# A three-layer perceiver step on eight cores: the first loads regrouped, the mask's widening shared out, the key parts cut into quarters

## The chip, the cores and the metric

One Trainium2 chip, 8 cores. Every core runs the same program on its own inputs; there is no traffic between them. Cores 0 to 3 compute batch 0, cores 4 to 7 batch 1, and each of the four keeps another 32 of the 128 output columns. The metric is the device time of the slowest core in microseconds, the median over runs.

## The reference, cut to what matters

`x` is (2, 128, 128), the context (2, 2048, 128). Two layers:

```
# layer 0
q, k, v = norm(x) @ Wq + bq, ctx @ Wk + bk, ctx @ Wv + bv
x1 = x + softmax(where(mask_a == 0, -1e9, q k^T / sqrt(128))) v @ Wo + bo       # mask_a: (1, 128, 2048) int32
x2 = x1 + norm(x1) + alpha * (decayed causal linear attention of norm(x1)) @ W_read^T
x3 = x2 + top-2 mixture of 8 experts on norm(x2)
# layer 1
x4 = x3 + 16-head attention of norm(x3) over ctx, mask_b (2, 128, 2048) int32, times fside (2, 128, 2048) behind the softmax
x5 = x4 + one-head causal self attention on norm(x4)
out = x5 + soft mixture of 16 experts x 64 slots on norm(x5)
```

All inputs are float32 or int32.

## The kernel before

Each engine has its program written out by hand, in order, with semaphores between them; nothing is planned automatically. What stands first in an engine's list holds up what stands behind it. Matmuls in float32 take two passes each in the profile.

**Loads (SyncE, lines 246 to 257).** All are issued in one queue at the start: `start` (identity and x, 256 columns), `first` (806 columns: the first layer's weights, the second layer's key weights `wk1`, `select`), then for each half of the 2048 context positions the transposed context `ctx_t` and the first mask `mask0`, then the context in rows `ctx_r`, the slots' embeddings, `second`, `third`, the second mask `mask1` and `g_t`.

**First attention.** x is normalised (`normalise(x[0], 0)`), query and key weights are folded into one 128x128 matrix on TensorE (L887), and the scores are four products of 512 columns (L903). VectorE widens the int32 mask to float (L573) and adds it to the scores while keeping the running minimum (L581), quarter by quarter; from the minimum it makes the row's bias (L591). ScalarE takes the exponentials in quarters (L370); TensorE transposes them (L922), VectorE (L611) or ScalarE (L375) copies them out, and TensorE multiplies them with the context (L929). The sum goes through `t1` (L629) and a last product (L946) into x1 (L633).

**Key parts.** The second layer's keys are needed as three bf16 parts whose sum is the float32 key. `project_keys` (L908) writes the keys into four PSUM banks, each as soon as VectorE has read that quarter's scores. ScalarE rounds the first part of a half (`first_part`, L379); VectorE subtracts it (`without_first`, L599); ScalarE rounds the second part (`second_part`, L383); VectorE subtracts again (`third_part`, L606), in quarters, four in all. SyncE waits for two quarters of a half and stores three parts (L264), waits for all six stores (L265), and reads them back in another layout with each row repeated (L269, L273): heads 0 to 3 first, then heads 4 to 15. Behind these in the same queue come the last stage's weights.

**x1 to x3.** From x1 a linear attention gives x2 (L649) and a mixture of experts x3; VectorE does third parts and the statistics of the slots' embeddings (L626) in its pauses. ScalarE copies the values out of PSUM, widens the second mask (L406) and copies `t0` (L408), for which the product that gives x2 waits (L969).

**Second attention.** For each of 16 heads four score products (L1024), masking on VectorE (L717), exponentials on ScalarE, transposes and products with the values. Head 4 is the first that waits for the second pair of key reads (`keys_in1`, L1015).

`keep_busy(name, bank)` issues matmuls whose results nobody reads; `BUSY` holds how many.

Of the kernel before, what the change touches and what calls it, by code (L numbers as in the profile page):

```python
# [12 lines left out]
ALU = mybir.AluOpType  # L13
ACT = mybir.ActivationFunctionType
# [3 lines left out]
I32 = mybir.dt.int32  # L18
# [31 lines left out]
BUSY = {"loads": 9, "gates": 2, "queries' rows": 5, "query parts": 3, "first exponentials": 2,  # L50
# [32 lines left out]
start_in first_in second_in third_in ctxt_in0 ctxt_in1 ctxr_in mask0_in0 mask0_in1 mask1_in g_in slots_in wg_in wu_in wd_in bd_in  # L83
ones_set own_ready dve_chain pool_chain spread_ready
var_ready rstd_ready xn_ready xnt_psum xnt_ready
fold_src fold_psum fold_ready qp_psum qp_ready row_psum
mask1_ready s0_psum s0_masked s0_args s0_exp pt0_psum pt0_ready pt0_late o0_psum o0_ready y0_psum
# [32 lines left out]
def build(nc, a, out, k_dram):  # L120
    with ExitStack() as ctx:
# [12 lines left out]
        wk_and_bias = first[:, 128:257]  # L134
# [61 lines left out]
        flag, nflag, bias0, m0c, rinv0 = (cols[:, 4 + i:5 + i] for i in range(5))  # L196
        den0_parts, den0 = cols[:, 12:16], cols[:, 17:18]
# [98 lines left out]
        def _(pool):  # L296
# [11 lines left out]

            pool.memset(ones[:, :], 1.0).then_inc(s["ones_set"], 1)  # L309
# [5 lines left out]
            pool.wait_ge(s["first_in"], 16)  # L315
            for tile in range(2):
# [39 lines left out]
        def _(act):  # L356
            act.wait_ge(s["first_in"], 16)
# [5 lines left out]
            act.wait_ge(s["fold_psum"], 3)  # L363
            act.activation(folds[:, 129:385], ps[:, 7, 129:385], ACT.Copy).then_inc(s["fold_ready"], 1)


            act.wait_ge(s["s0_args"], 1)
            for q in range(4):
                row = lg[:, 0, q * 512:(q + 1) * 512]
                act.activation(row, row, ACT.Exp, bias=bias0, scale=nflag, accum_out=den0_parts[:, q:q + 1])\  # L370
                   .then_inc(s["s0_exp"], 1)

            def copy_p0(q):
                act.wait_ge(s["pt0_psum"], q + 1)
                act.activation(p0_t[:, q * 512:(q + 1) * 512], ps[:, P0_BANKS[q], :], ACT.Copy).then_inc(s["pt0_late"], 1)  # L375

            def first_part(half):
                act.wait_ge(s["kp_psum"], 2 * half + 2)
                act.activation(part(0, half), wide(half), ACT.Identity, bias=w["wk1_b"]).then_inc(s["kp_first"], 1)  # L379

            def second_part(half):
                act.wait_ge(s["kp_left"], half + 1)
                act.activation(part(1, half), k_full[:, half, :], ACT.Copy).then_inc(s["kp_second"], 1)  # L383
# [7 lines left out]
            copy_p0(2)  # L391
            first_part(1)
            copy_p0(3)
# [3 lines left out]
            second_part(0)  # L397
# [116 lines left out]
        def _(dve):  # L514
# [29 lines left out]
            def fold_sources():  # L544
                dve.wait_ge(s["first_in"], 16)
                dve.tensor_tensor(t2[:, 0:1], w["bq"], w["bk"], ALU.mult).then_inc(s["fold_src"], 1)
                dve.tensor_scalar(wob[:, :], w["wo"], w["bv"], None, ALU.mult).then_inc(s["fold_src"], 1)

            normalise(x[0], 0, fold_sources)
# [7 lines left out]
            dve.wait_ge(s["decay_exp"], 1)  # L557
            dve.tensor_scalar(e1col, e1col, 1.0, None, ALU.add).then_inc(s["decay_one"], 1)


# [8 lines left out]
            def widen_mask(first_quarter, quarters):  # L569

                row = mask0[:, first_quarter * 512:(first_quarter + quarters) * 512]
                dve.wait_ge(s[f"mask0_in{first_quarter // 2}"], 16)
                step(dve.tensor_scalar(row, row.bitcast(I32), 0, MASKED, ALU.is_equal, ALU.mult))  # L573
                return chain[0]

            wide_until = [widen_mask(0, 2)] * 4
            for q in range(4):
                at = slice(q * 512, (q + 1) * 512)
                dve.wait_ge(s["dve_chain"], wide_until[q])
# [3 lines left out]
                if q < 2:  # L583
                    wide_until[q + 2] = widen_mask(q + 2, 1)
# [7 lines left out]
                                     op0=ALU.subtract, op1=ALU.mult).then_inc(s["s0_args"], 1)  # L592
            dve.wait_ge(s["decay_log"], 1)
            dve.tensor_scalar(lgam, lgam, -1.0, None, ALU.mult).then_inc(s["decay_one"], 1)

            def without_first(half):

                dve.wait_ge(s["kp_first"], half + 1)
                dve.scalar_tensor_tensor(out=k_full[:, half, :], in0=wide(half), scalar=w["wk1_b"], in1=part(0, half),  # L599
                                         op0=ALU.add, op1=ALU.subtract).then_inc(s["kp_left"], 1)  # L600
# [29 lines left out]
            third_part(0, 1)  # L630
# [4 lines left out]
            normalise(x[1], 1, lambda: third_part(1, 0))  # L635
# [3 lines left out]
            third_part(1, 1)  # L639
# [6 lines left out]
            embedding_statistics(0, 1)  # L646
# [5 lines left out]
            normalise(x[2], 2, lambda: embedding_statistics(2, 3, 4))  # L652
# [16 lines left out]
            link(dve.tensor_reduce(rank, cube[2], AX_X, ALU.add))  # L669
            dve.wait_ge(s["router_exp"], 1)  # L670
# [8 lines left out]
            step(dve.reciprocal(pair, pair))  # L679
            dve.wait_ge(s["ht_psum"], 2)  # L680
# [188 lines left out]
        def _(pe):  # L869
# [16 lines left out]
            pe.wait_ge(s["first_in"], 16)  # L886
# [23 lines left out]
            for q in range(3):  # L910
                project_keys(q)
# [403 lines left out]
```

## Time and profile before

| | us |
|---|---|
| median of 3 runs | 163.78 (163.05 to 164.79) |
| the profiled execution | 165.58 |
| its span on the slowest core (core 6) | 163.5 |
| spans of the other cores | 156.7 to 162.2 |
| TensorE busy on core 6 | 137.7 (84%) |
| VectorE | 111.0 (68%) |
| ScalarE | 89.2 (55%) |
| GpSimd | 54.8 (34%) |

The span runs from the first to the last instruction of a core; the time of the run holds what lies around it too. Times in the rows are microseconds from the span's start. A value in brackets behind an instruction is the idle time of its engine before it, with what ended it. TensorE is busy 84% on average, but the transfers decide some stages; the chain of waits shows which.

### The profile page before, as it was taken

The numbers are of one execution on the slowest core, as the hardware profiler recorded it, in microseconds if no ns is written. First come the engines' busy times: TensorE is split into PE (matmuls) and PEld (weight loads), VectorE is DVE, ScalarE is ACT, GpSimd is POOL, SyncE is SP. The second block draws the span as 40 slices with busy tenths as digits, with TensorE's granted clock in tenths as the row PEclk, the third lists the DMA queues.
The fourth block names the chain that finished last, engine by engine and source line by source line (L and its number), as shares of the span: only waits on it lengthen the run. The fifth ranks groups of instructions, "written<-read, shape, count | busy, mean of one in ns | idle before, by whom it ended". The sixth has DMA issues, their size and how long they took to land.

```text
span 163.5 us, 2864 instructions; the slowest of 8 cores (156.7 to 163.5 us)
## 1 busy us (share of the span) xinstructions
PE 137.7 (84%) x1088; PEld 92.9 (57%) x1088; DVE 111.0 (68%) x248; ACT 89.2 (55%) x147; POOL 54.8 (34%) x63
## 2 busy tenths in 40 slices
PE   7599578678958986069999999999998877999994
PEld 7453167565836754025666666666675766555553
DVE  1350848875568779036999999999863544798862
ACT  3530099545705769416789879898930310664440
POOL 4500000210017854503566676767686100000000
PEclk9857999975998589857999999999999997899999
DMA  6899999772999999889600000000894000000000
GB/s 80 237 294 199 317 333 345 256 245 52 196 186 150 144 128 158 94 331 421 256 0 0 4 0 0 6 2 0 192 224 100 4 0 0 0 0 4 0 2 4
DMA packets 3805, 20.30 MB, mean 124 GB/s; under 512 B 624, under 2 KB 880, under 8 KB 2800
## 3 DMA queue, kind: packets, MB, share of 16 engines
q1 hardware_dynamic: 3792, 20.13, 50.5%
q8 instruction: 8, 0.13, 0.3%
q14 instruction: 5, 0.04, 0.1%
HBM read 18.54 MB, written 1.59 MB: 123 GB/s over the span
## 4 chain that ended last, share of the span: by engine, by line
PE 47%; DMA 28%; DVE 7%; issue 6%; ACT 5%; SPq 4%; POOL 1%; POOLq 0%; DVEq 0%
DMA keys_space<-k_dram 18%; PE ps L1043 17%; PE ps L1062 10%; DMA early<-in_mask 8%; PE ps L1024 4%; PE ps L1158 4%; ACT lg L370 2%; PE ps L1135 2%; DMA k_dram<-saved 2%; PE ps L1167 2%; PE ps L1178 2%; SPq L269 1%; PE ps L1140 1%; DVE lg L581 1%; PE ps L1209 1%
## 5 line engine op out<-in xcount | busy, mean ns | idle before, releaser
L343 POOL TENSOR_TENSOR weighted<-pc,g_t 128x512 f32<-128x512 f32 x30 | 37.8, 1282 | 27.4 <-ACT pc L438 27.4
L717 DVE CUSTOM_DVE_ANT_0 lg<-ps,mask 128x2048 f32<-128x2048 f32 x16 | 36.7, 2292 | 10.2 <-PE ps L1024 9.7
L1043 PE MATMUL ps<-start,lg 128*128 128x128 f32 x256 | 36.6, 290 | 0.9 <-ACT lg L429 0.9
L1043 PEld LDWEIGHTS ps<-start,lg 128*128 128x128 f32 x256 | 29.1, 147 | 13.9 <-issue 9.0
L429 ACT ACTIVATE lg<-lg,cols 128x2048 f32<-128x2048 f32 x16 | 32.1, 2007 | 9.0 <-DVE cols L717 9.0
L727 DVE TENSOR_TENSOR weighted<-ps,g_t 128x512 f32<-128x512 f32 x34 | 21.8, 684 | 3.1 <-PE ps L1043 3.1
L438 ACT ACTIVATE pc<-ps 128x512 f32<-128x512 f32 x30 | 16.3, 583 | 7.1 <-PE ps L1043 7.1
L307 POOL TENSOR_TENSOR rstd<-ve,minus_half 128x1 f32<-128x1 f32 x6 | 3.7, 615 | 46.5 <-DVE ve L532 46.5
L1062 PE MATMUL ps<-weighted,v 128*32 128x256 f32 x256 | 17.6, 400 | 0.0
L1024 PE MATMUL ps<-keys_space,queries 56*128 56x512 bf16 x64 | 10.8, 420 | 7.1 <-DMA keys_space<-k_dram 6.1
L880 PE MATMUL ps<-ones 128*128 128x128 f32 x80 | 12.9, 309 | 1.0 <-POOL ones L309 1.0
L880 PEld LDWEIGHTS ps<-ones 128*128 128x128 f32 x80 | 11.8, 223 | 1.8 <-POOL ones L309 1.0
L1062 PEld LDWEIGHTS ps<-weighted,v 128*32 128x32 f32 x256 | 7.1, 112 | 5.9 <-issue 2.6
L370 ACT ACTIVATE lg<-lg,cols 128x512 f32<-128x512 f32 x4 | 3.2, 802 | 10.9 <-DVE cols L591 10.9
L1024 PEld LDWEIGHTS ps<-keys_space,queries 56*128 56x128 bf16 x64 | 1.9, 96 | 10.1 <-DMA keys_space<-k_dram 6.4
L499 ACT ACTIVATE weighted<-ps 128x256 f32<-128x256 f32 x8 | 3.1, 382 | 5.6 <-PE ps L1167 5.6
L903 PE MATMUL ps<-context,t 128*128 128x512 f32 x8 | 6.1, 932 | 0.0
L956 PEld LDWEIGHTS ps<-second,context 128*128 128x128 f32 x32 | 5.4, 254 | 1.0 <-issue 1.0
L908 PE MATMUL ps<-context,first 128*128 128x512 f32 x8 | 4.2, 619 | 1.8 <-DVE cols L581 1.8
L424 ACT ACTIVATE queries<-ps 128x512 bf16<-128x512 f32 (+2 forms) x5 | 2.4, 507 | 6.0 <-PE ps L1005 6.0
L956 PE MATMUL ps<-second,context 128*128 128x128 f32 x32 | 5.5, 336 | 0.0
L573 DVE TENSOR_SCALAR early<-early 128x512 f32<-128x512 int32 (+1 forms) x3 | 1.5, 516 | 5.6 <-DMA early<-in_mask 5.6
(236 smaller groups left out, 211.6 us busy)
## 6 DMA issues: line engine op xcount, KB each, us to landing
keys_space<-k_dram SPq DMA_DIRECT2D x2, 1152.0 KB
early<-in_wu SPq DMA_DIRECT2D x1, 2048.0 KB, 33.7
context<-in_wg SPq DMA_DIRECT2D x1, 2048.0 KB, 38.8
keys_space<-in_bgu SPq DMA_DIRECT2D x2, 1024.0 KB, 9.8
k_dram<-saved SPq DMA_DIRECT2D x6, 256.0 KB, 3.3
context<-in_ctx_t SPq DMA_DIRECT2D x2, 512.0 KB, 8.4
early<-in_mask SPq DMA_DIRECT2D x2, 512.0 KB, 11.2
context<-in_ctx_r SPq DMA_DIRECT2D x1, 1024.0 KB, 16.6
```

Of the source, the lines that this page charges most:

```text
L343: pool.tensor_tensor(weights[i // 2 % 2][:, 4 * q:4 * q + 4, i % 2, :], pc[:, n % COPIES, :].rearrange("p (c n) -> p c n", c=4), g_t[:, 4 ...
L370: act.activation(row, row, ACT.Exp, bias=bias0, scale=nflag, accum_out=den0_parts[:, q:q + 1])\
L429: act.activation(ring[i % 3], ring[i % 3], ACT.Exp, bias=mn[:, i % 3:i % 3 + 1], scale=-1.0, accum_out=den1[:, i:i + 1]).then_inc(s["exp_r ...
L438: act.activation(pc[:, n % COPIES, :], ps[:, BANK[i, q], :], ACT.Copy).then_inc(s["pt_copied"], 1)
L717: dve.tensor_tensor_reduce(ring[i % 3], ps[:, 0:4, :].rearrange("p a n -> p (a n)"), mask1[:, :], 1.0, FAR, ALU.add, ALU.min, mn[:, i % 3: ...
L727: dve.tensor_tensor(weights[i // 2 % 2][:, 4 * q:4 * q + 4, i % 2, :], ps[:, BANK[i, q], :].rearrange("p (c n) -> p c n", c=4), g_t[:, 4 * ...
L880: mm(ps[:, bank, 0:128], ones[:, :], ones[:, :], start=True, stop=True)
L956: ins = mm(ps[:, q, n * 128:(n + 1) * 128], ctx_t[:, t:t + 128], w["wv1"], start=True, stop=True)
L1024: ins = mm(ps[:, 2 * tile + half, :], queries[rows, i, :], keys[rows, i, half * 512:(half + 1) * 512], start=True, stop=True)
L1043: ins = tp(ps[:, bank, n * 128:(n + 1) * 128], ring[i % 3][:, c * 128:(c + 1) * 128], ident)
L1062: ins = mm(ps[32 * j:32 * j + 32, VALUE_BANKS[g], 0:256], v[:, c, 32 * (i // 4):32 * (i // 4) + 32], weights[g % 2][:, c, :, :].rearrange( ...
L1158: ins = mm(ps[64 * j:64 * j + 64, bank + p % 2, 0:F1], slots_t[:, 2 * p + j, :], weight[:, 2 * p + j, :], start=True, stop=True)
```

## The change

- `START` takes over from `FIRST` what the fold of the queries needs (`wq_t`, `wk_t`, `bk`, `bq`, `decay`, `log_alpha`): 516 columns. `FIRST` keeps 546 and is loaded behind the first mask.
- `ctx_t` and `mask0` are each one load of whole rows of 2048 instead of two halves. `second` is loaded before the slots' embeddings.
- The decay columns and a product of biases are computed from `start`, early. The product `wob` moves from VectorE to GpSimd, and the matmuls that use it and the copy of their result (ScalarE to VectorE) move behind the scores.
- ScalarE widens quarters 1 to 3 of the first mask as relu(1e9 - 1e9 m), VectorE quarter 0, after which it does the four minima.
- ScalarE does `first_part(0)` ahead of the exponentials; it copies only quarter 2 of the transposed exponentials, VectorE the others.
- `without_first` works in quarters (four instead of two); `project_values` waits by quarter. The four third parts move to later places in VectorE's order, the embeddings' statistics too.
- Eight pairs of busy matmuls at the start instead of nine; six new ones (`"context"`) before the scores.

```diff
-START = (("ident", 128), ("x", D))
-FIRST = (("wq_t", 128), ("wk_t", 128), ("bk", 1), ("wv_t", 128), ("wo", 128), ("bo_rows", 128),
-         ("bq", 1), ("bv", 1), ("decay", 1), ("log_alpha", 1), ("wk1_b", 1), ("wk1", 128), ("select", 4 * DH))
+START = (("ident", 128), ("x", D), ("wq_t", 128), ("wk_t", 128), ("bk", 1), ("bq", 1), ("decay", 1), ("log_alpha", 1))
+FIRST = (("wk1", 128), ("wv_t", 128), ("wo", 128), ("bo_rows", 128), ("bv", 1), ("wk1_b", 1), ("select", 4 * DH))
...
 SyncE
             sp.dma_start(start[:, :], a["start"]).then_inc(s["start_in"], 16)
+            sp.dma_start(ctx_t, a["ctx_t"]).then_inc(s["ctxt_in"], 16)
+            sp.dma_start(mask0.bitcast(I32), a["mask0"]).then_inc(s["mask0_in"], 16)
             sp.dma_start(first[:, :], a["first"]).then_inc(s["first_in"], 16)
-            for half in range(2):
-                at = slice(half * HALF, (half + 1) * HALF)
-                sp.dma_start(ctx_t[:, at], a["ctx_t"][:, at]).then_inc(s[f"ctxt_in{half}"], 16)
-                sp.dma_start(mask0[:, at].bitcast(I32), a["mask0"][:, at]).then_inc(s[f"mask0_in{half}"], 16)
             sp.dma_start(ctx_r, a["ctx_r"]).then_inc(s["ctxr_in"], 16)
+            sp.dma_start(second[:, :], a["second"]).then_inc(s["second_in"], 16)
             sp.dma_start(se[:, :, :], a["slots"]).then_inc(s["slots_in"], 16)
-            sp.dma_start(second[:, :], a["second"]).then_inc(s["second_in"], 16)
...
 ScalarE
+            act.wait_ge(s["mask0_in"], 16)
+            for q in range(1, 4):
+                row = mask0[:, q * 512:(q + 1) * 512]
+                act.activation(row, row.bitcast(I32), ACT.Relu, scale=-MASKED, bias=wide_bias).then_inc(s["mask0_wide"], 1)
...
+            first_part(0)
             act.wait_ge(s["s0_args"], 1)
             for q in range(4):
                 row = lg[:, 0, q * 512:(q + 1) * 512]
                 act.activation(row, row, ACT.Exp, bias=bias0, scale=nflag, accum_out=den0_parts[:, q:q + 1])\
                    .then_inc(s["s0_exp"], 1)
-            first_part(0)
-            copy_p0(2)
+            act.wait_ge(s["pt0_psum"], 3)
+            act.activation(p0_t[:, 1024:1536], ps[:, P0_BANKS[2], :], ACT.Copy).then_inc(s["pt0_act"], 1)
             first_part(1)
-            copy_p0(3)
+            second_part(0)
             act.wait_ge(s["second_in"], 16)
             act.wait_ge(s["decay_one"], 2)
             act.activation(w["steps"], w["steps"], ACT.Exp, scale=lgam).then_inc(s["decay_log"], 1)
-            second_part(0)
             second_part(1)
...
 VectorE
-            wide_until = [widen_mask(0, 2)] * 4
+            dve.wait_ge(s["mask0_in"], 16)
+            link(dve.tensor_scalar(mask0[:, 0:512], mask0[:, 0:512].bitcast(I32), 0, MASKED, ALU.is_equal, ALU.mult))
             for q in range(4):
...
-            for q in range(2):
-                dve.wait_ge(s["pt0_psum"], q + 1)
-                dve.tensor_copy(p0_t[:, q * 512:(q + 1) * 512], ps[:, P0_BANKS[q], :]).then_inc(s["pt0_ready"], 1)
+            without_first(0)
+            copy_p0(0)
+            without_first(1)
+            copy_p0(1)
+            dve.wait_ge(s["fold_ready"], 3)
+            link(dve.tensor_tensor(xb[:, :], x[0], w["bo_rows"], ALU.add))
+            step(dve.tensor_tensor(xb[:, :], xb[:, :], folds[:, 257:385], ALU.add))
+            copy_p0(3)
             dve.wait_ge(s["s0_exp"], 4)
             link(dve.tensor_reduce(den0, den0_parts, AX_X, ALU.add))
             step(dve.reciprocal(rinv0, den0))
-            dve.wait_ge(s["fold_ready"], 3)
-            link(dve.tensor_tensor(xb[:, :], x[0], w["bo_rows"], ALU.add))
-            without_first(0)
-            without_first(1)
-            step(dve.tensor_tensor(xb[:, :], xb[:, :], folds[:, 257:385], ALU.add))
-            third_part(0, 0)
+            without_first(2)
...
             dve.tensor_copy(t1[:, :], ps[:, 6, 0:N]).then_inc(s["o0_ready"], 1)
-            third_part(0, 1)
+            without_first(3)
...
-            normalise(x[1], 1, lambda: third_part(1, 0))
+            normalise(x[1], 1, lambda: third_part(0, 0))
...
             keep_transpose(1)
-            third_part(1, 1)
+            third_part(0, 1)
...
-            embedding_statistics(0, 1)
+            third_part(1, 0)
...
-            normalise(x[2], 2, lambda: embedding_statistics(2, 3, 4))
+            normalise(x[2], 2, lambda: third_part(1, 1))
+            embedding_statistics(0, 1)
...
 TensorE
+            keep_busy("context", 3)
             pe.wait_ge(s["qp_ready"], 1)
+            pe.wait_ge(s["ctxt_in"], 16)
             for q in range(4):
-                if q % 2 == 0:
-                    pe.wait_ge(s[f"ctxt_in{q // 2}"], 16)
...
+            pe.wait_ge(s["first_in"], 16)
+            project_keys(0)
+            project_keys(1)
+            pe.wait_ge(s["fold_src"], 1)
+            mm(ps[:, 7, 129:257], w["wv_t"], w["wo"], start=True, stop=True)
+            mm(ps[:, 7, 257:385], ones[:, :], wob[:, :], start=True, stop=True).then_inc(s["fold_psum"], 1)
+            project_keys(2)
...
             transpose_first(0)
-            project_keys(3)
             transpose_first(1)
+            project_keys(3)
             pe.wait_ge(s["ctxr_in"], 16)
```

## Rows read from the trace of the kernel before

**Rows 1.** Page, core 6: the chain that ended last, share of the span by line.
```profile
DMA keys_space<-k_dram 18%; PE ps L1043 17%; PE ps L1062 10%; DMA early<-in_mask 8%; PE ps L1024 4%; PE ps L1158 4%; ACT lg L370 2%; PE ps L1135 2%; DMA k_dram<-saved 2%; PE ps L1167 2%; PE ps L1178 2%; SPq L269 1%; PE ps L1140 1%; DVE lg L581 1%; PE ps L1209 1%
```

**Rows 2.** Chain in order of time, core 6: start us, length us, what.
```profile
3.04 13.88 DMA early<-in_mask
...
20.45 3.30 ACT lg L370 x8
...
34.58 3.07 DMA k_dram<-saved
37.67 0.59 SPq L269
...
41.69 29.24 DMA keys_space<-k_dram
...
70.98 1.03 PE ps L1024 x3
```

**Rows 3.** Timeline, TensorE, core 6: start, length, engine, line, operation, [idle before].
```profile
70.98 1.03 PE L1024 MATMUL ps<-keys_space,queries 56*128 56x512 bf16 x4 [6.12 <-DMA keys_space<-k_dram]
```

**Rows 4.** Timeline, VectorE, core 6: the first loads, the mask and the minima.
```profile
3.18 0.29 DVE L530 BATCH_NORM_STATS2 stats<-start 128x6 f32<-128x128 f32 x1 [3.18 <-DMA start<-in_start]
...
6.01 0.16 DVE L546 TENSOR_TENSOR t<-first 128x1 f32<-128x1 f32 x1 [2.13 <-DMA first<-in_first]
...
16.95 0.43 DVE L573 TENSOR_SCALAR early<-early 128x512 f32<-128x512 int32 x1 [4.71 <-DMA early<-in_mask]
...
18.30 0.75 DVE L581 CUSTOM_DVE_ANT_0 lg<-ps,early,cols 128x512 f32<-128x512 f32 x1
...
19.09 0.75 DVE L581 CUSTOM_DVE_ANT_0 lg<-ps,early,cols 128x512 f32<-128x512 f32 x1
```

**Rows 5.** Busy time by 2 us, core 6; last: PEclk, DMA share, GB/s.
```profile
12.00:14.00 2.00, 2.00 (x4) 0.68 (x3) 0.23 (x2) 0.00 (x0) 0.00 (x0) 0.50 1.09 176
...
22.00:24.00 2.00, 2.00 (x15) 1.47 (x14) 1.29 (x2) 2.00 (x7) 0.00 (x0) 1.00 1.04 334
```

**Rows 6.** Chain in order of time, core 3: the first mask's second half.
```profile
3.03 10.98 DMA early<-in_mask
```

**Rows 7.** Timeline, TensorE, core 6: scores, keys, first transpose, last products with context.
```profile
9.30 6.09 PE L903 MATMUL ps<-context,t 128*128 128x512 f32 x8
...
18.10 2.13 PE L908 MATMUL ps<-context,first 128*128 128x512 f32 x4 [1.85 <-DVE cols L581]
21.41 0.66 PE L922 MATMUL ps<-start,lg 128*128 128x128 f32 x4 [1.18 <-ACT lg L370]
...
25.86 2.17 PE L929 MATMUL ps<-weighted,context 128*128 128x128 f32 x16
```

**Rows 8.** Timeline, ScalarE, core 6: a first key part, the second mask, t0's copy.
```profile
25.22 1.11 ACT L379 ACTIVATE saved<-ps,first 128x1024 bf16<-128x1024 f32 x1
...
32.06 1.99 ACT L406 ACTIVATE mask<-mask 128x1024 f32<-128x1024 int32 x2
33.96 0.27 ACT L408 ACTIVATE t<-ps 128x128 f32<-128x128 f32 x1
```

**Rows 9.** Timeline, VectorE, core 6: t1, x1, last third part, x2, its variance.
```profile
28.70 0.29 DVE L629 COPY t<-ps 128x128 f32<-128x128 f32 x1
...
29.56 0.35 DVE L633 SCALAR_TENSOR_TENSOR x<-ps,cols,xb 128x128 f32<-128x128 f32 x1
...
32.67 0.68 DVE L606 TENSOR_TENSOR saved<-early,saved 128x512 bf16<-128x512 f32 x1
...
34.91 0.35 DVE L649 SCALAR_TENSOR_TENSOR x<-ps,cols,xb 128x128 f32<-128x128 f32 x1 [0.62 <-PE ps L969]
...
35.84 0.15 DVE L532 TENSOR_SCALAR ve<-mv 128x1 f32<-128x1 f32 x1
```

**Rows 10.** The second mask's load, core 6: SyncE's issue in the timeline.
```profile
6.79 0.74 SPq L256 DMA_DIRECT2D mask<-in_mask  x1
```

**Rows 11.** Transfers by line, core 6: KB each, us from issue to landing.
```profile
mask<-in_mask SPq DMA_DIRECT2D x1, 1024.0 KB, 23.2
```

More of the change, by code:

```diff
@@ L47 @@
 QUERY_BANKS = (3, 4, 5, 6, 7)
-BUSY = {"loads": 9, "gates": 2, "queries' rows": 5, "query parts": 3, "first exponentials": 2,
+BUSY = {"loads": 8, "context": 6, "gates": 2, "queries' rows": 5, "query parts": 3, "first exponentials": 2,
         "soft mixture's rows": 5, "normalised heads": 2, "output's rows": 2, "self attention's rows": 4,
@@ L133, in build @@
         ident = w["ident"]
-        wk_and_bias = first[:, 128:257]
+        wk_and_bias = start[:, 384:513]
         ones = sb("ones", [128, 128])
@@ L315, in _ @@
             pool.wait_ge(s["first_in"], 16)
+            pool.tensor_scalar(wob[:, :], w["wo"], w["bv"], None, ALU.mult).then_inc(s["fold_src"], 1)
             for tile in range(2):
@@ L361, in _ @@
             act.activation(alpha, w["log_alpha"], ACT.Exp).then_inc(s["decay_exp"], 1)
[L363 to L375, printed above, removed]
+            act.wait_ge(s["wide_bias_set"], 1)
+            act.wait_ge(s["mask0_in"], 16)
+            for q in range(1, 4):
+                row = mask0[:, q * 512:(q + 1) * 512]
+                act.activation(row, row.bitcast(I32), ACT.Relu, scale=-MASKED, bias=wide_bias).then_inc(s["mask0_wide"], 1)
             def first_part(half):
                 act.wait_ge(s["kp_psum"], 2 * half + 2)
+                if half == 0:
+                    act.wait_ge(s["first_in"], 16)
                 act.activation(part(0, half), wide(half), ACT.Identity, bias=w["wk1_b"]).then_inc(s["kp_first"], 1)
             def second_part(half):
-                act.wait_ge(s["kp_left"], half + 1)
+                act.wait_ge(s["kp_left"], 2 * half + 2)
                 act.activation(part(1, half), k_full[:, half, :], ACT.Copy).then_inc(s["kp_second"], 1)
@@ L390, in _ @@
             first_part(0)
-            copy_p0(2)
+            act.wait_ge(s["s0_args"], 1)
+            for q in range(4):
+                row = lg[:, 0, q * 512:(q + 1) * 512]
+                act.activation(row, row, ACT.Exp, bias=bias0, scale=nflag, accum_out=den0_parts[:, q:q + 1])\
+                   .then_inc(s["s0_exp"], 1)
+            act.wait_ge(s["pt0_psum"], 3)
+            act.activation(p0_t[:, 1024:1536], ps[:, P0_BANKS[2], :], ACT.Copy).then_inc(s["pt0_act"], 1)
             first_part(1)
-            copy_p0(3)
+            second_part(0)
             act.wait_ge(s["second_in"], 16)
@@ L542, in _, with early_products @@
             dve.wait_ge(s["start_in"], 16)
[L544 to L549, printed above, removed]
+            def early_products():
+                dve.tensor_tensor(t2[:, 0:1], w["bq"], w["bk"], ALU.mult).then_inc(s["row_src"], 1)
+                dve.wait_ge(s["decay_exp"], 1)
+                dve.tensor_scalar(e1col, e1col, 1.0, None, ALU.add).then_inc(s["decay_one"], 1)
+            normalise(x[0], 0, early_products)
             dve.tensor_reduce(own[:, :], ident.rearrange("p (j o) -> p o j", o=OWN), AX_X, ALU.add).then_inc(s["own_ready"], 1)
@@ L567, in _ @@
             link(dve.tensor_scalar(rowc, row_sums[:, 0:1], row_sums[:, 1:2], -S0_SCALE, ALU.add, ALU.mult))
[L569 to L574, printed above, removed]
-            wide_until = [widen_mask(0, 2)] * 4
+            dve.wait_ge(s["mask0_in"], 16)
+            link(dve.tensor_scalar(mask0[:, 0:512], mask0[:, 0:512].bitcast(I32), 0, MASKED, ALU.is_equal, ALU.mult))
             for q in range(4):
                 at = slice(q * 512, (q + 1) * 512)
-                dve.wait_ge(s["dve_chain"], wide_until[q])
+                if q:
+                    dve.wait_ge(s["mask0_wide"], q)
                 dve.wait_ge(s["s0_psum"], q + 1)
@@ L592, in _, with without_first @@
                                      op0=ALU.subtract, op1=ALU.mult).then_inc(s["s0_args"], 1)
+            dve.wait_ge(s["fold_psum"], 3)
+            dve.tensor_copy(folds[:, 129:385], ps[:, 7, 129:385]).then_inc(s["fold_ready"], 1)
             dve.wait_ge(s["decay_log"], 1)
             dve.tensor_scalar(lgam, lgam, -1.0, None, ALU.mult).then_inc(s["decay_one"], 1)
-            def without_first(half):
+            def without_first(q):
+                half, at = q // 2, slice(q % 2 * 512, (q % 2 + 1) * 512)
                 dve.wait_ge(s["kp_first"], half + 1)
-                dve.scalar_tensor_tensor(out=k_full[:, half, :], in0=wide(half), scalar=w["wk1_b"], in1=part(0, half),
+                dve.scalar_tensor_tensor(out=k_full[:, half, at], in0=ps[:, q, :], scalar=w["wk1_b"], in1=part(0, half)[:, at],
                                          op0=ALU.add, op1=ALU.subtract).then_inc(s["kp_left"], 1)
@@ L669, in _ @@
             link(dve.tensor_reduce(rank, cube[2], AX_X, ALU.add))
+            embedding_statistics(2)
             dve.wait_ge(s["router_exp"], 1)
@@ L679, in _ @@
             step(dve.reciprocal(pair, pair))
+            embedding_statistics(3, 4)
             dve.wait_ge(s["ht_psum"], 2)
@@ L890, in _ @@
             pe.wait_ge(s["fold_ready"], 1)
-            pe.wait_ge(s["fold_src"], 2)
-            mm(ps[:, 7, 129:257], w["wv_t"], w["wo"], start=True, stop=True)
-            mm(ps[:, 7, 257:385], ones[:, :], wob[:, :], start=True, stop=True).then_inc(s["fold_psum"], 1)
             pe.wait_ge(s["xnt_ready"], 1)
@@ L925, in weigh_context @@
             def weigh_context(q):
-                pe.wait_ge(s["pt0_late" if q >= 2 else "pt0_ready"], q % 2 + 1)
+                if q == 2:
+                    pe.wait_ge(s["pt0_act"], 1)
+                else:
+                    pe.wait_ge(s["pt0_ready"], min(q + 1, 3))
                 for c in range(4 * q, 4 * q + 4):
```

27 lines of the change are left out of this document (12 added, 15 removed).

## The prediction

> **What bounds the kernel now.** I read the page first, and in it the chain that ended last [rows 1]. Its largest piece that is not steady TensorE work is a transfer, the reading back of the key parts from memory. The chain in order of time [rows 2] then gives the skeleton: the second half of the first mask lands at 16.92 us, the last store of key parts lands at 37.65, the eight reads of the parts follow from 37.67, and the last of them lands at 70.93. Only then can TensorE multiply head 4, for which it has been idle 6.12 us [rows 3]. From there to the end of the span, 92.5 us, nothing of the change is touched. So the change is worth what it moves in one place: the moment when all key parts are stored, which needs all four pieces of the third part. Anything that makes x1, x2, x3 and heads 0 to 3 earlier only lengthens that idle time of 6.12 us.
>
> Times below count from M, the landing of the first mask's last piece; before, M = 16.95 us on the slowest core (first instruction it releases [rows 4]).
>
> **The mask, when it lands (gain).** Before, two loads of 128 and 403 KB and 2 MB of context and mask come in a row; the first lands at 3.18, the second at 6.01 [rows 4]. After, one load of 258 KB (516 columns) stands ahead of the 2 MB, and the other 273 KB of the first weights (546 columns) come behind it. On the line between the two landings, 258 KB are in at 3.18 + 2.83 x 130/403 = 4.09 us. The 2 MB then take what they took, 16.95 - 6.01 = 10.94 us: M falls to 15.03, a gain G = 1.9 us. Bounds: below, the 273 KB (0.28 MB) that no longer stand ahead, at the best rate in the rows, 334 GB/s [rows 5], 0.8 us; above, the 2 MB too at that rate, 6.3 us from 4.09, M = 10.4 and G = 6.5. I take 1.9, because it keeps this core's own pace over this very stretch; the 334 GB/s are seen only later, with 8 KB rows, while the 4 KB rows at 12 to 14 us ran at 176 GB/s [rows 5]. That low rate is not the row length alone: core 3 has its mask at 14.01 with the same rows [rows 6].
>
> The Trainium skill ("DMA: Bandwidth & Descriptors", Bandwidth) advises loads of at least 1 MiB for 75% of the peak; the change turns four loads of 512 KB into two of 1 MiB, so by that rule the gain would lie towards the upper bound.
>
> **M to the exponentials (loss).** Before, half of the mask is widened ahead of M, so between M and the row bias stand two widenings, three masked minima and small columns: the last minimum starts at 19.09 = M + 2.14 [rows 4]. After, VectorE widens one quarter (0.44 with its wait) and then does all four minima, 0.79 us from start to start (18.30, 19.09): the last starts at M + 0.44 + 3 x 0.79 = M + 2.81, 0.67 later. ScalarE's three widenings cost nothing: halves of 128x1024 take 1.0 each [rows 8], so quarters about 0.6, ready at M + 0.6, 1.2 and 1.8 where they are wanted at 1.2, 2.0 and 2.8. ScalarE then does the first key part ahead of the exponentials. It needs two key products, 2.13 for two [rows 7], the first from M + 1.2: M + 3.3, and the part takes 1.0 [rows 8]: M + 4.4, against a bias ready at M + 4.1. So the exponentials begin at M + 4.4 instead of 3.5 (20.45 [rows 2]): 0.9 later in all.
>
> **To x1.** From the first transpose (21.41) to the end of the last product with the context (25.86 + 2.17 = 28.03) TensorE runs without a gap for 6.6 us [rows 7]. The change leaves these instructions there, so moving copies between ScalarE and VectorE gains nothing in it: they end at M + 12.0 instead of 11.1. What is gained is that no third part stands ahead of the copy of that result (0.67 us between 28.03 and 28.70), so x1 starts at about M + 12.9 instead of 12.6 [rows 9]. Quarters instead of halves for "without the first part" add one fixed cost each, some 0.05 us, beside TensorE.
>
> **To x2.** What ends last before x2 is ScalarE: the second mask's two halves (32.06 for 1.99), then the copy at 33.96 [rows 8]. The second key part of the second half now waits for VectorE's fourth quarter (M + 13.1), ending near M + 14.1; copies and mask follow 0.3 to 0.6 later than before. x2 starts at M + 18.35 instead of 17.96.
>
> **The third parts (loss).** Before, the last third part runs after the transpose of x1, 32.67 to 33.35 = M + 16.4. After, it runs in x2's normalisation, behind the variance: x2's start + 0.93 + 0.15 + 0.68 (34.91, 35.84 and 32.67 [rows 9]) = M + 20.1. That is 3.7 later. Behind it nothing changes: three stores are issued, about 0.6 each, and the last lands; from 33.35 to 37.67 that is 4.3 us. The first half's stores leave later too but are out of the way by then.
>
> **The rest at nothing:** two load issues fewer on SP (it is far ahead of the transfers); `second` before `slots` (both wanted later than they land); ScalarE's table loads and the decay columns, now early in the wait for the mask; wob's product on GpSimd; the embeddings' statistics, moved into waits of 0.5 us after x2 that now lie wholly inside the longer idle time before head 4; six busy pairs on TensorE while the loads come in.
>
> **Sum.** Key parts stored 3.7 - 1.9 = 1.8 us later, and head 4 with them. The profiled execution took 165.58 us, 1.1% above the median of 163.78; its sum would be 167.4. On the median that is 163.8 + 1.8 = **165.6 us**. About 1% (1.64 us) is what a measurement here can tell from no change, so this forecast lies on the bound; its own range is 164.9 to 166.4, most of it above 165.4.
>
> **Rivals.**
> - *The loads gain more, up to a new gate* (chance 0.28; 163.9 to 165.3 us). ScalarE widens the second mask only when it has landed, at 6.79 + 23.2 = 30.0 us [rows 10, 11], and would come to it at M + 15.4. From G = 2.3 it waits there, and since the bytes ahead of that load are the same as before, it lands earlier only by what the 2 MB gain in rate. With a G of 2.3 to 3.7 the loss is 1.4 to 0. For it: cores like core 3 show the same bytes 3 us earlier [rows 6]. Against: the slowest core is the measure, and its loads were slow in pieces, not throughout.
> - *The whole rows run at the later rate* (0.12; about 161.5 to 162.1 us, faster). Place: the 2 MB ahead of M. Price: G up to 6.5 with the second mask as much earlier, so 3.7 - 6.5 = -2.8 at most; it decides from G = 3.7, and beats 1% from 5.3, which is a mask at 11.6 us. For it: the 8 KB rows of 22 to 24 us moved 334 GB/s on this very core [rows 5]. Against: eight cores load at once in both kernels, and core 3, the quick one, had less than 4 us to give. This is also what the skill's rule on 1 MiB loads would do here.
> - *TensorE is late for the keys* (0.17; 166.4 to 167.6 us). The key weights now land behind the mask: 273 KB at 334 GB/s are M + 0.9, in time, at 176 they are M + 1.6, late. And the score products took from 9.30 to 15.39 for eight passes, a wait for context among it, so about 1.5 us each [rows 7]; if the clock is that low when the key products run, two take 3 us instead of 2.1. Either puts the exponentials, ScalarE being in order behind the first part, 0.8 to 2 us later. For it: the granted clock was 0.50 at 12 to 14 us and 1.00 later [rows 5].
> - *The idle time before head 4 isn't what ends last* would make all of it nothing; 6.12 us of wait say no, and it is in the 0.28.
>
> **Chances.** Forecast 0.43, of which 0.28 above the 1% bound and 0.15 below. Slower 0.17 + 0.28 = 0.45; within 1% 0.28 + 0.15 = 0.43; faster 0.12. The range for 8 in 10 reaches from the gate's case down, 163.0, to most of TensorE's, 167.2; outside are the quick loads (0.12) and a little above.
>
> **What would show it.** First mask landing at about 15 on the slowest core (14.0 to 13 on quick ones); exponentials 4.4 after it; x1 near M + 13; the last third part in x2's normalisation; first read of key parts at 39.4 instead of 37.67; TensorE's wait ahead of head 4 grown to some 9 us, and the stretch behind it still 92 us. I am wrong if the reads start before 38, or if their 33 us (37.67 to 70.93) are not the same length.

## The result

The changed kernel takes 165.83 us (median of 4 runs, 165.59 to 167.1) against 163.94 for the kernel before (4 runs, 163.05 to 164.79): ratio 1.0127, 95% interval 1.008 to 1.0175. The forecast was 165.6 us, 1.8 above before; measured are 1.9. That agreement is partly luck: several terms of the sum were off and cancelled. Here and below the medians in us are over all runs, while the ratios leave out executions in which the cores of one die ran at a lower granted clock and took longer.

The profiled execution of the changed kernel took 165.59 us with a span of 163.7 on its slowest core (core 4). The one of before had been 1.1% above its median, so the two profiled spans (163.5 and 163.7 on the slowest cores, 160.9 and 161.5 on the mean of the cores) say less than the medians; the stages inside them, taken as means over the eight cores, say more. They add up to the difference of these two executions, not to the 1.9 us between the medians.

| mean of the 8 cores, us | before | after | difference | forecast |
|---|---|---|---|---|
| M: last of the first mask lands | 14.98 | 12.07 | -2.9 | -1.9 |
| M to first exponential | 3.51 | 4.97 | +1.5 | +0.9 |
| to x1 | 9.11 | 8.99 | -0.1 | -0.6 |
| to x2 | 5.30 | 5.33 | 0.0 | +0.1 |
| x2's start to the end of the last third part | -1.51 | +1.68 | +3.2 | +3.3 |
| to the first key read | 4.82 | 5.37 | +0.6 | 0 |
| to the score products of head 4 | 32.5 | 31.8 | -0.7 | 0 |
| score products of head 4, from the start | 68.67 | 70.16 | +1.5 | +1.8 |
| from there to the end of the span | 92.2 | 91.3 | -0.9 | 0 |

The rows behind it, for the slowest core of the changed kernel. First VectorE and ScalarE in the timeline (start, length, instruction, idle time before it with its releaser), to be set beside [rows 4], [rows 8] and [rows 9]:

```profile
11.75 0.43 DVE L565 TENSOR_SCALAR early<-early 128x512 f32<-128x512 int32 x1 [2.64 <-DMA early<-in_mask]
13.29 0.69 DVE L571 CUSTOM_DVE_ANT_0 lg<-ps,early 128x512 f32<-128x512 f32 x1 [1.11 <-PE ps L900]
...
16.02 0.75 DVE L571 CUSTOM_DVE_ANT_0 lg<-ps,early,cols 128x512 f32<-128x512 f32 x1
...
17.14 0.22 DVE L579 SCALAR_TENSOR_TENSOR cols<-cols 128x1 f32<-128x1 f32 x1
...
27.38 0.35 DVE L629 SCALAR_TENSOR_TENSOR x<-ps,cols,xb 128x128 f32<-128x128 f32 x1
...
32.62 0.35 DVE L645 SCALAR_TENSOR_TENSOR x<-ps,cols,xb 128x128 f32<-128x128 f32 x1 [0.28 <-PE ps L973]
...
33.62 0.68 DVE L597 TENSOR_TENSOR saved<-early,saved 128x512 bf16<-128x512 f32 x1
...
17.59 1.11 ACT L373 ACTIVATE saved<-ps,first 128x1024 bf16<-128x1024 f32 x1 [3.90 <-PE ps L905]
18.61 0.80 ACT L388 ACTIVATE lg<-lg,cols 128x512 f32<-128x512 f32 x1
...
40.10 0.60 SPq L267 DMA_DIRECT2D keys_space<-k_dram  x1
```

The mask is there 5 us earlier than on the slowest core before, but VectorE then stands 1.11 us for the first score product, the row's bias is ready at 17.36, and ScalarE, held by the first key part in front of the exponentials, starts them only at 18.61. The last third part runs behind x2, from 33.62, where before it ran ahead of x2. The same core's TensorE (the counterpart of [rows 3] and [rows 7]):

```profile
8.53 2.91 PE L879 MATMUL ps<-ones 128*128 128x128 f32 x12
11.22 4.62 PE L900 MATMUL ps<-context,t 128*128 128x512 f32 x8
15.68 1.88 PE L905 MATMUL ps<-context,first 128*128 128x512 f32 x4
...
19.56 1.45 PE L924 MATMUL ps<-start,lg 128*128 128x128 f32 x8 [0.69 <-ACT lg L388]
20.84 1.02 PE L905 MATMUL ps<-context,first 128*128 128x512 f32 x2
21.71 1.05 PE L934 MATMUL ps<-weighted,context 128*128 128x128 f32 x8
...
24.36 2.10 PE L934 MATMUL ps<-weighted,context 128*128 128x128 f32 x16
...
49.09 1.03 PE L1028 MATMUL ps<-keys_space,queries 56*128 56x512 bf16 x4 [1.58 <-DMA keys_space<-k_dram]
...
71.85 1.03 PE L1028 MATMUL ps<-keys_space,queries 56*128 56x512 bf16 x4 [7.34 <-DMA keys_space<-k_dram]
```

The wait ahead of head 4 has grown from 6.12 to 7.34 us. The late reads also hold up head 0: TensorE waits 1.58 us for the first group of keys here, and 0.92 to 1.97 us on three other cores, where the kernel before has no such wait on any core. What x1, x2 and x3 gained stands in these two waits.

### The profile page after: what moved, and what is told of

It reads as the page before. It is cut to its first block, busy times and chain, and to the rows that moved or that the text cites. A ratio compares the mean times of both kernels' runs of the same rounds, so it can differ in the third digit from the quotient of the medians.

```text
span 163.7 us, 2888 instructions; the slowest of 8 cores (159.3 to 163.7 us)
## 1 busy us (share of the span) xinstructions
PE 137.9 (84%) x1098; PEld 95.2 (58%) x1098; DVE 110.9 (68%) x249; ACT 90.1 (55%) x148; POOL 55.7 (34%) x65
## 4 chain that ended last, share of the span: by engine, by line
PE 59%; DMA 22%; issue 6%; DVE 5%; ACT 4%; SPq 3%; POOL 1%; POOLq 0%; DVEq 0%
PE ps L1047 17%; DMA keys_space<-k_dram 17%; PE ps L1066 10%; PE ps L1028 4%; PE ps L1162 4%; DMA k_dram<-saved 3%; PE ps L900 3%; PE ps L934 2%; DMA start<-in_start 2%; PE ps L879 2%; PE ps L1171 2%; PE ps L905 2%; PE ps L1182 2%; SPq L267 1%; PE ps L1139 1%
## 5 line engine op out<-in xcount | busy, mean ns | idle before, releaser
L1047 PE MATMUL ps<-start,lg 128*128 128x128 f32 x256 | 37.4, 295 | 0.9 <-ACT lg L428 0.9
L1047 PEld LDWEIGHTS ps<-start,lg 128*128 128x128 f32 x256 | 30.0, 150 | 13.5 <-issue 8.3
L437 ACT ACTIVATE pc<-ps 128x512 f32<-128x512 f32 x30 | 16.2, 583 | 8.9 <-PE ps L1047 8.9
L879 PE MATMUL ps<-ones 128*128 128x128 f32 x90 | 16.5, 339 | 1.0 <-POOL ones L308 1.0
L879 PEld LDWEIGHTS ps<-ones 128*128 128x128 f32 x90 | 15.0, 249 | 1.8 <-POOL ones L308 1.0
L874 PE MATMUL ps<-start,xn 128*128 128x128 f32 x6 | 2.1, 353 | 5.8 <-DVE xn L535 5.8
L1162 PE MATMUL ps<-context,lg 128*64 128x256 f32 x32 | 5.1, 395 | 0.0
L874 PEld LDWEIGHTS ps<-start,xn 128*128 128x128 f32 x6 | 0.9, 146 | 7.1 <-DVE xn L535 7.1
L476 ACT ACTIVATE lg<-ps,cols 128x128 f32<-128x128 f32 x4 | 1.4, 366 | 6.3 <-DVE cols L791 6.3
L1162 PE MATMUL ps<-early,lg 128*64 128x256 f32 x32 | 4.8, 379 | 0.0
L960 PEld LDWEIGHTS ps<-second,context 128*128 128x128 f32 x32 | 4.5, 219 | 0.5 <-issue 0.5
## 6 DMA issues: line engine op xcount, KB each, us to landing
early<-in_wu SPq DMA_DIRECT2D x1, 2048.0 KB, 31.8
```

What stands on the lines that cost most here:

```text
L437: act.activation(pc[:, n % COPIES, :], ps[:, BANK[i, q], :], ACT.Copy).then_inc(s["pt_copied"], 1)
L879: mm(ps[:, bank, 0:128], ones[:, :], ones[:, :], start=True, stop=True)
L960: ins = mm(ps[:, q, n * 128:(n + 1) * 128], ctx_t[:, t:t + 128], w["wv1"], start=True, stop=True)
L1047: ins = tp(ps[:, bank, n * 128:(n + 1) * 128], ring[i % 3][:, c * 128:(c + 1) * 128], ident)
L1162: ins = mm(ps[64 * j:64 * j + 64, bank + p % 2, 0:F1], slots_t[:, 2 * p + j, :], weight[:, 2 * p + j, :], start=True, stop=True)
```

## The experiments

Each ratio is against runs of the kernel before on the same chip. "Mean" is the mean over the eight cores of the profiled execution.

### The third parts back at their old places

```diff
+            third_part(0, 0)
             dve.wait_ge(s["o0_psum"], 1)
...
             without_first(3)
+            third_part(0, 1)
...
-            normalise(x[1], 1, lambda: third_part(0, 0))
+            normalise(x[1], 1, lambda: third_part(1, 0))
...
-            third_part(0, 1)
+            third_part(1, 1)
...
-            third_part(1, 0)
...
-            normalise(x[2], 2, lambda: third_part(1, 1))
+            normalise(x[2], 2)
```

> The changed kernel with the four third parts back at the places they had before (ahead of t1's copy, ahead of x1, in x1's normalisation, behind its transpose). Theory (the key parts' storing decides): the last third part ends 3.1 us earlier than in the changed kernel (33.0 us there on the mean of the cores), at 30 us, the first key read starts near 35.5 instead of 38.4 and the time is 2 to 3 us under the changed kernel, so 0.5 to 1 us under the kernel before. Rival (the place of the third parts is covered by other waits, the loss came from the transfers themselves): first read within 1 us of 38.4, time within 1 us of the changed kernel.

Measured: 164.17 us (10 runs) against 164.6, ratio 0.9986 (0.9939 to 1.0033); with 1.0127 for the changed kernel that is 1.4% less, about 2.3 us. The last third part ends at 30.97 on the mean (33.04 in the changed kernel), 2.1 us earlier where 3.1 were expected, and the first read starts at 35.89 (38.41), 2.5 us earlier where 2.9 were. x1 is 1.2 us later and x2 0.8 later than in the changed kernel, and the time still falls: the moment of the storing decides, not x1. The gain lies within the expectation (2 to 3 us), towards its lower end; being below the kernel before is not shown.

On this kernel's slowest core, core 3, SyncE in the timeline:

```profile
28.46 5.50 SPq L262 DMA_DIRECT2D k_dram<-saved  x6
36.63 0.60 SPq L267 DMA_DIRECT2D keys_space<-k_dram  x1
```

The worst core starts to read at 36.63, where the worst core of the changed kernel starts at 40.10.

### Only the third parts and the embeddings' statistics moved, in the kernel before

```diff
-            third_part(0, 0)
...
-            third_part(0, 1)
...
-            normalise(x[1], 1, lambda: third_part(1, 0))
+            normalise(x[1], 1, lambda: third_part(0, 0))
...
-            third_part(1, 1)
+            third_part(0, 1)
...
-            embedding_statistics(0, 1)
+            third_part(1, 0)
...
-            normalise(x[2], 2, lambda: embedding_statistics(2, 3, 4))
+            normalise(x[2], 2, lambda: third_part(1, 1))
+            embedding_statistics(0, 1)
...
+            embedding_statistics(2)
...
+            embedding_statistics(3, 4)
```

> The kernel before with only the third parts (and the embeddings' statistics) moved to their new places. Theory: last third part at x2 + 1.7 us, 3.2 us later than before (31.4 on the mean of the cores), reads 2.5 to 3.5 us later (cores whose stores waited for the last loads lose less), time 166 to 167.3. Rival (covered): within 1 us of before.

Measured: 166.81 us, ratio 1.0151 (1.0086 to 1.0216). The last third part ends at x2 + 1.68, 33.67 on the mean (31.39 before), the first read starts at 38.41 (36.21). That is 2.2 us later, less than the 2.5 to 3.5 expected, because in this profiled execution the mask, whose load the edit does not touch, landed 0.7 us earlier (14.32 against 14.98 on the mean); counted from the mask's landing the reads are 2.9 us later. With the loads and the mask's path unchanged the move alone costs as much as the whole change does. Its slowest core, core 7, VectorE and SyncE in the timeline:

```profile
32.04 0.35 DVE L647 SCALAR_TENSOR_TENSOR x<-ps,cols,xb 128x128 f32<-128x128 f32 x1 [0.31 <-PE ps L970]
...
33.04 0.68 DVE L606 TENSOR_TENSOR saved<-early,saved 128x512 bf16<-128x512 f32 x1
...
38.77 0.59 SPq L269 DMA_DIRECT2D keys_space<-k_dram  x1
```

The piece starts 1.00 us behind x2's start; the sum had 1.08.

### The loads in halves again

```diff
-            sp.dma_start(ctx_t, a["ctx_t"]).then_inc(s["ctxt_in"], 16)
-            sp.dma_start(mask0.bitcast(I32), a["mask0"]).then_inc(s["mask0_in"], 16)
+            for half in range(2):
+                at = slice(half * HALF, (half + 1) * HALF)
+                sp.dma_start(ctx_t[:, at], a["ctx_t"][:, at]).then_inc(s["ctxt_in"], 16)
+                sp.dma_start(mask0[:, at].bitcast(I32), a["mask0"][:, at]).then_inc(s["mask0_in"], 16)
...
-            pe.wait_ge(s["ctxt_in"], 16)
+            pe.wait_ge(s["ctxt_in"], 32)
```

and 32 for the mask on both engines.

> The changed kernel with context and first mask loaded in halves again (context, mask, context, mask; all waits for both halves). Theory that the regrouped first load alone brings the mask earlier: it still lands near 12.1 us on the mean of the cores. Theory that the whole rows bring most of it: it lands at 13 to 14 us (before: 15.0). The time moves by what the mask moves, up to 1.5 us over the changed kernel, less where the score products are what ends last.

Measured: 170.01 us, ratio 1.0337 (1.0261 to 1.0412). The mask lands at 13.46 on the mean: of the 2.9 us by which the changed kernel has it earlier, 1.5 are in the regrouped first load and 1.4 in the whole rows. This split is rough. With the very same loads the mask landed at 14.98, 14.32 and 14.49 in the three kernels with the old loads (the kernel before, the one of the section above, and the kernel before with three groups below), so the gain may be as small as 2.3 us and the share of the first load 0.9. The edit also turns two loads into four, and the runs do not part the length of the rows from the number of loads. The Trainium skill ("DMA: Bandwidth & Descriptors", Bandwidth) advises loads of at least 1 MiB; the runs agree in the direction, with 12.07 against 13.46 us for the same bytes.

The time rose by 2.1% over the changed kernel, about 3.4 us, more than the 1.5 us that either theory allowed, because the edit did a second thing: TensorE waits here for both halves of the context, and the second now lands behind the first half of the mask. On core 3, the slowest, TensorE and VectorE in the timeline, then TensorE's granted clock (third number from the end, in the view by stretches):

```profile
6.98 1.58 PE L881 MATMUL ps<-ones 128*128 128x128 f32 x12
13.49 6.58 PE L902 MATMUL ps<-context,t 128*128 128x512 f32 x8 [4.92 <-DMA context<-in_ctx_t]
...
14.68 0.43 DVE L567 TENSOR_SCALAR early<-early 128x512 f32<-128x512 int32 x1 [7.11 <-DMA early<-in_mask]
...
20.25 0.75 DVE L573 CUSTOM_DVE_ANT_0 lg<-ps,early,cols 128x512 f32<-128x512 f32 x1 [0.36 <-PE ps L902]
```

```profile
10.00:12.00 2.00, 0.00 (x0) 0.00 (x0) 0.00 (x0) 0.00 (x0) 0.00 (x0) 1.00 0.93 212
12.00:14.00 2.00, 0.51 (x1) 0.50 (x2) 0.00 (x0) 0.00 (x0) 0.00 (x0) 0.63 1.01 406
14.00:16.00 2.00, 2.00 (x3) 0.67 (x2) 0.74 (x2) 1.32 (x3) 0.64 (x2) 0.50 1.03 416
```

TensorE stood idle 4.92 us, its granted clock fell to 0.50 (1.2 GHz), and the score products took 6.58 us (4.62 on core 4 of the changed kernel). So this run parts the mask's landing cleanly (a time of arrival), but its total mixes the row length with the late context.

### No busy matmuls ahead of the scores

```diff
-"context": 6
+"context": 0
```

> The changed kernel without the six pairs of busy matmuls ahead of the scores. Theory that these pairs make the scores late on the cores with early loads: there the score products start at 9 to 9.5 us instead of 11.2, the exponentials start 4.3 us behind the mask on all cores (changed kernel: 4.3 on four cores, up to 6.9 on others), 0.5 to 1.5 us gained on those. Rival: without them the granted clock falls to 1.2 GHz, the products take 1.5 us each instead of 1.0, and the exponentials start no earlier or later on most cores; the time is within 1 us either way.

Measured: 167.57 us, ratio 1.0188 (1.0102 to 1.0273), 0.6% above the changed kernel's ratio with overlapping intervals. The products do start earlier, 8.81 on core 4, but they last 6.16 us and end at 14.97 where the changed kernel's end at 15.84:

```profile
8.81 6.16 PE L900 MATMUL ps<-context,t 128*128 128x512 f32 x8 [0.55 <-DMA context<-in_ctx_t]
```

The line's instructions on the same core, in this kernel and then in the changed one (duration in ns, least, median, most):

```profile
L900 PE MATMUL ps<-context,t x8: 592/1061/1190, 8.8 to 14.4; 128*128 128x512 f32 x8
```

```profile
L900 PE MATMUL ps<-context,t x8: 592/593/1061, 11.2 to 15.2; 128*128 128x512 f32 x8
```

The first exponential is 4.5 to 6.5 us behind the mask (changed kernel 4.3 to 6.9), on the mean 5.3. The rival held on the mean: without the busy matmuls the median pass takes 1061 ns instead of 593 on five cores and 805 to 825 on the other three, and the score products end at 14.46 instead of 13.67. Only on cores 4, 5 and 6, where the busy matmuls themselves took 2.91 us in the changed kernel, do the products end earlier without them, by 0.5 to 0.9 us. The granted clock that the profile gives for this stretch doesn't always follow. On core 4 and then on core 5 of this kernel, in the view by stretches:

```profile
10.00:12.00 2.00, 2.00 (x3) 0.81 (x3) 0.00 (x0) 0.00 (x0) 0.00 (x0) 1.00 0.97 279
```

```profile
10.00:12.00 2.00, 2.00 (x3) 0.67 (x2) 0.47 (x2) 0.51 (x1) 0.00 (x0) 0.50 0.95 322
```

It reads 1.00 on the one and 0.50 on the other, and the passes have the same durations (median 1061 ns on both). Here I go by the durations.

### The key reads in three groups

```diff
-            for n, heads in enumerate((slice(0, FIRST_HEADS), slice(FIRST_HEADS, HEADS))):
+            for n, heads in enumerate((slice(0, FIRST_HEADS), slice(FIRST_HEADS, SECOND_HEADS), slice(SECOND_HEADS, HEADS))):
...
+                if i == SECOND_HEADS:
+                    pe.wait_ge(s["keys_in2"], 16 * 2 * 2)
```

with `SECOND_HEADS = 8`. First in the kernel before:

> The kernel before with the key reads in three groups (heads 0 to 3, 4 to 7, 8 to 15) instead of two, four transfers more to issue. Theory (the landing of the last read decides, all else has slack): heads 4 to 7 need only about 8 us of reading more behind the first four heads, so they are there before TensorE asks for them, and the idle time of 5 to 6 us ahead of head 4 goes or shrinks to under 1 us, with heads 8 to 15 landing some 70 us in, in time for TensorE, which needs 4 x 3.7 us for heads 4 to 7: 158 to 160 us. Rival (something else stands close behind the keys, as the second mask's or the values' path): gain under 2 us.

Measured: 156.56 us against 164.66, ratio 0.9514 (0.9474 to 0.9554), 8.1 us less and more than expected. The wait ahead of head 4 is gone on all cores. On the slowest core of this kernel (core 5), TensorE in the timeline at head 4:

```profile
64.02 0.61 PE L1027 MATMUL ps<-keys_space,queries 56*128 56x512 bf16 x4
64.55 0.65 PE L1046 MATMUL ps<-start,lg 128*128 128x128 f32 x4
65.14 1.07 PE L1065 MATMUL ps<-weighted,v 128*32 128x256 f32 x16
66.14 1.53 PE L1046 MATMUL ps<-start,lg 128*128 128x128 f32 x12
```

The 2 us beyond the idle time are what TensorE's clock cost behind it. In the kernel before, the same groups behind the wait, in the same order, start with the score products of [rows 3] and go on so (timeline, core 6; then one line of the view by stretches, where the granted clock is 0.50, that is 1.2 GHz; it is 1.00 again at 76 us, and 1.00 from 58 to 70 us on core 5 with three groups):

```profile
71.94 1.11 PE L1043 MATMUL ps<-start,lg 128*128 128x128 f32 x4
72.98 1.94 PE L1062 MATMUL ps<-weighted,v 128*32 128x256 f32 x16
74.85 1.82 PE L1043 MATMUL ps<-start,lg 128*128 128x128 f32 x12
```

```profile
72.00:74.00 2.00, 2.00 (x18) 1.21 (x20) 1.95 (x1) 0.60 (x1) 0.23 (x1) 0.50 0.89 363
```

Against 0.65, 1.07 and 1.53 that is 1.6 us, and 0.4 more in the score products (1.03 for [rows 3], 0.61 here): 2.0 us. With the 6.1 us of idle time it makes the 8.1. Over all cores the two parts are less neat: the idle time was 4.8 us on the mean, the stretch from head 4 to the end is 2.1 us shorter (90.1 against 92.2), and 0.8 us lie ahead of head 0, where the edit changes nothing.

Then in the changed kernel:

> The changed kernel with the same three groups. Theory: the late storing (38.4 instead of 36.2) is now covered but for the reads of heads 0 to 3, and x3's path is 1.5 us ahead, so its time is within 1 us of the kernel before with three groups, and may be below it: 157.5 to 160. Rival (the change costs something beside the storing's moment): 1.5 us or more slower than the kernel before with three groups.

Measured: 155.27 us, ratio 0.941 (0.9363 to 0.9456), 1.3 us below the kernel before with three groups, a little more than the 1 us expected. The same change that costs 1.3% with two groups gains about 1% with three. The first head's score products start at 46.95 on the mean against 47.65, which is 0.7 of the 1.3 us; head 4's start 0.3 earlier, and from there to the end it is 89.1 against 90.1 us, for which no cause is shown. The critical chain on this kernel's slowest core holds no key transfer any more; it goes from the mask over x1, the second mask's widening and x2 (chain in order of time, core 5). On three other cores head 0 still waits for its keys, as on core 1 (second fence, timeline):

```profile
1.62 10.37 DMA early<-in_mask
...
27.78 1.89 ACT mask L406 x2
...
30.66 0.36 DVE x L646
...
47.00 0.94 PE ps L1031 x4
```

```profile
46.65 1.03 PE L1031 MATMUL ps<-keys_space,queries 56*128 56x512 bf16 x4 [1.49 <-DMA keys_space<-k_dram]
```

And with the third parts back as well:

> Both: three groups, and the third parts at their old places in the changed kernel. Theory: first reads at 36, x3 ahead of the kernel before; nothing of the change's early gain is lost behind the storing, 0.5 to 1.5 us below the kernel before with three groups, 157 to 159. Rival (first reads of heads 0 to 3 are needed no earlier than they land in either order): equal to the changed kernel with three groups within 0.5 us.

Measured: 155.37 us, ratio 0.9424 (0.937 to 0.9479): the same as without. Once the reads are in three groups, storing 2 us earlier (first read at 35.54 against 37.61) buys nothing in the total. Both figures on record fit, the theory's (0.5 to 1.5 us below the kernel before with three groups; it is 1.2) and the rival's (within 0.5 us of the changed kernel with them), so this run does not decide between them. The rival's reason is not quite what the traces show: on three cores of the changed kernel with three groups head 0 waits 0.75 to 1.49 us for its keys and here on none, and head 0 starts 0.5 us earlier on the mean (46.42); the stretch behind head 4 is 1.1 us longer in this execution (90.2), which takes it back. The best version measured is one of these two; the runs do not part them.

## Why the forecast held, step by step

- **Where the time is decided** was right. Moving only the third parts and the statistics costs the whole loss (1.0151), moving the third parts alone back takes it away (0.9986), and covering the storing by three groups turns the sign.
- **The third parts' price** (x2's start + 1.76 expected) was measured at + 1.68, on the changed kernel and on the kernel with this edit alone.
- **The mask's landing was mis-sized.** I kept the core's own pace of before for the 2 MB and got G = 1.9; it was 2.9 on the mean of these two executions (2.3 at the least, going by the other two with the old loads), and 4.2 between the latest landings (16.95 and 12.73). With the loads in halves the mask is 1.4 us later. The step that took 1.9 "because it keeps this core's own pace" is the one that failed; the value lay between it and the upper bound of 6.5. So the condition of the first rival came, a G above 2.3, but not its price: the loss was 1.9 us and not 1.4 to 0, because the next two stages took the surplus back.
- **M to the exponentials**: 4.4 was right where TensorE was ready, 4.3 on four cores. On the other four it was 4.7 to 6.9, the largest on the slowest core. There TensorE goes from the score products straight into the key products, and these hold the first key part, which ScalarE does ahead of the exponentials: on core 4 a mask that comes at 11.75 meets score products that end at 15.84 and key products that end at 17.56. On all four the row's bias is ready 0.5 to 1.3 us before the exponentials start, so it is the key part that they wait for. I had this place as a rival (TensorE late for the keys), but for key products at a low clock or late weights. The key products were not slow (1.88 us for two against 2.13), and core 1 alone waited for the weights, at no loss; they began late behind the score products, of which the first passes took up to 1114 ns and most 593. It took back 0.6 of the 1.0 us that the mask gained beyond the sum.
- **To x1** I had 0.5 us too little. "The change leaves these instructions there" overlooked their order: the second transpose now stands ahead of the fourth key product and waits for the second exponential. In the rows above the two transposes take 1.45 us from 19.56, and the stretch to the end of the last product with the context is 6.9 us instead of 6.6. The rest of the 0.5 is in cores 0 and 1 (9.6 and 9.8 us from the exponentials to x1, 8.8 on the others), where the same products take longer, 1.25 us for eight instead of 1.05; why is open.
- **To x2**: the forecast's gate, the second mask, was met on one core, core 3, whose chain in order of time reads

```profile
5.04 22.43 DMA mask<-in_mask
27.49 2.00 ACT mask L405 x2
...
30.55 0.36 DVE x L645
```

  The others came to it after it had landed, though every one has its first mask 4.2 us or more ahead of the 16.95 that I counted from. ScalarE came to it later than the sum had it (M + 16.5 on the mean instead of 15.4), and the load itself came earlier, at 25.5 to 27.8 us (26.3 to 30.0 before).
- **Stores to reads** were 4.8 us before and 5.4 after, where the sum held them the same (4.3 on core 6). Over all kernels here it is 4.2 to 5.9 us on single cores, with means from 4.4 to 5.4. What sets it stays open; I did not try it.
- **The rest at nothing** was not all nothing. From x2 to the score products of head 0 it is 16.2 us on the mean instead of 15.6. One part is the last third part itself: beside it GpSimd takes 0.93 us for the inverse root of x2's normalisation, beside the statistics that stood there before 0.55 (timelines, GpSimd: core 6 before, then core 4 after), and x2's normalised rows come 2.13 us behind x2 instead of 1.75. It is 2.12 or 2.13 in every kernel with the third part there and 1.75 in every one without.

```profile
36.08 0.55 POOL L307 TENSOR_TENSOR rstd<-ve,minus_half 128x1 f32<-128x1 f32 x1 [4.42 <-DVE ve L532]
```

```profile
33.78 0.93 POOL L305 TENSOR_TENSOR rstd<-ve,minus_half 128x1 f32<-128x1 f32 x1 [4.29 <-DVE ve L531]
```

  The other part is the wait for head 0's keys. With two groups both vanish in the wait ahead of head 4. For the other terms that I put at nothing the runs show neither a cost nor that there is none.
- **The signs I named.** On the slowest core the reads start at 40.1 (39.4 forecast), and 91.9 us lie behind head 4 (92 forecast). Missed are the mask there (11.75, not 15), x1 at M + 15.6 instead of 13, and the wait ahead of head 4 (7.3, not some 9). One of the two signs that I would be wrong came too: from the first read to head 4 it is 31.8 us on this core instead of 33, so the reads are not quite the same length.

So the sum's errors up to head 4 cancelled: 1.0 us too little gained at the mask against 1.1 us too little lost at the exponentials and x1, and the stores' 0.6 against the reads' 0.7. Behind head 4 the two profiled executions differ by another 0.9 us the other way, with no cause shown, so that their spans differ by 0.6 us on the mean where the medians differ by 1.9. The price that the forecast turned on, 3.3 us for the place of the third parts (3.2 measured), was read from rows and needed no luck.

## What to carry to other kernels

Before moving work to where an engine has a pause, ask which transfer waits for it: here four subtractions of 0.68 us went to later places, the last of them behind x2, and the reads of 3.5 MB slipped with it (it ends 2.1 us earlier with the old places, and the reads start 2.5 us earlier). Behind a long transfer that is waited for as one piece, here all that the work ahead of it gained was lost; one more cut in it (8.1 us) was worth four times what the whole change cost (1.9 us), and only then did the earlier x1 show. A sum whose total is right is not yet a sum whose terms are right: set each stage's mean over the cores beside its term.

## What the runs showed that I had not expected

The idle time ahead of head 4 costs more than itself: 6.1 us of waiting, and 2.0 us more in the matmuls behind it at 1.2 GHz. And with the same bytes ahead, context and mask in whole 8 KB rows had landed 1.4 us before those in two halves of 4 KB rows (12.07 and 13.46 us, one profiled execution each, mean of 8 cores; the four other kernels with whole rows had 11.90 to 12.36). Third, matmuls nearly double in duration while the granted clock still reads 1.00, as told at the run without busy matmuls. Fourth, the same small GpSimd instruction takes 0.93 us beside one VectorE instruction and 0.55 beside another, as told above.
